# A three-layer graph network with feed-forward blocks: second layer three groups behind the first, a hidden group in an aggregate bank, residual and low part moved, loop written out

**Profiler page.** One profiled execution on the slowest core, in us unless ns is written; L12 is line 12 of the kernel. 1 busy time (PEld: TensorE's weight loads), 2 busy tenths in 40 slices (PEclk: granted clock), 3 DMA queues, 4 the chain that ended last, 5 costly groups with the idle time before them and its releaser, 6 DMA issues.

```text
span 2681.7 us, 51493 instructions
## 1 busy us (share of the span) xinstructions
PE 2435.0 (91%) x16007; PEld 1692.9 (63%) x16104; DVE 2120.2 (79%) x7192; ACT 2038.2 (76%) x4202; POOL 1682.6 (63%) x1617
## 2 busy tenths in 40 slices
PE   2799999999999999999999998999999999999962
PEld 2576666666666666666666666666666666666641
DVE  3777898878888887888878788888878889877753
ACT  2577878778787887778787787778887888878753
POOL 2365666657765676667765677656765667656662
PEclk9899999999999999999999999999999999999985
DMA  5111221123211231112211222112321122112110
GB/s 171 32 24 25 64 64 29 25 52 75 52 36 22 48 88 41 29 37 72 65 35 26 52 68 61 29 28 48 80 49 29 37 64 64 35 34 44 44 37 31
DMA packets 299321, 130.35 MB, mean 49 GB/s; under 512 B 210960, under 2 KB 297744, under 8 KB 299024
## 3 DMA queue, kind: packets, MB, share of 16 engines
q1 hardware_dynamic: 299024, 126.81, 20.1%
HBM read 59.66 MB, written 16.78 MB: 29 GB/s over the span
## 4 chain that ended last, share of the span: by engine, by line
PE 53%; ACT 23%; DVE 13%; issue 9%; POOL 1%; SPq 1%; DMA 1%; DVEq 0%; another core or an unknown queue 0%; ACTq 0%; POOLq 0%
PE psH L441 21%; PE psY L455 20%; PE psG L424 5%; ACT e L565 4%; ACT L572 3%; ACT L565 3%; DVE nhl L668 3%; ACT psH L572 3%; ACT ghi L572 3%; DVE glo L684 2%; ACT nhl L616 2%; PE psT L411 2%; PE psT L418 2%; ACT le L565 2%; PE psT L511 2%
## 5 line engine op out<-in xcount | busy, mean ns | idle before, releaser
L455 PE MATMUL psY<-w2h,ghi 128*128 128x256 f16 x3072 | 839.4, 273 | 91.7 <-DVE glo L684 76.9
L455 PE MATMUL psY<-w2h,glo 128*128 128x256 f16 x3072 | 838.2, 273 | 0.0
L455 PE MATMUL psY<-w2l,ghi 128*128 128x256 f16 x3072 | 838.1, 273 | 0.0
L572 ACT ACTIVATE ghi<-psH,b1col 128x512 f16<-128x512 f32 x768 | 529.2, 689 | 392.3 <-PE psH L441 380.6
L684 DVE TENSOR_TENSOR glo<-psH,ghi 128x512 f16<-128x512 f32 x768 | 526.6, 686 | 280.7 <-ACT psH L572 276.8
L441 PE MATMUL psH<-hth,w1h 128*128 128x512 f16 x1536 | 583.4, 380 | 17.9 <-issue 8.6
L441 PE MATMUL psH<-htl,w1h 128*128 128x512 f16 x1536 | 583.4, 380 | 0.0
L441 PE MATMUL psH<-hth,w1l 128*128 128x512 f16 x1536 | 583.3, 380 | 0.0
L572 ACT ACTIVATE psH<-psH,b1col 128x512 f32<-128x512 f32 x768 | 507.7, 661 | 0.0
L455 PEld LDWEIGHTS psY<-w2h,ghi 128*128 128x128 f16 x3072 | 300.4, 98 | 232.8 <-DVE glo L684 135.7
L455 PEld LDWEIGHTS psY<-w2l,ghi 128*128 128x128 f16 x3072 | 300.9, 98 | 89.4 <-issue 0.3
(11 more groups left out here) (93 smaller groups left out, 4398.3 us busy)
## 6 DMA issues: line engine op xcount, KB each, us to landing
xin<-in_x_dram SPq DMA_DIRECT2D x32, 512.0 KB, 3.8
x<-in_x_dram SPq DMA_DIRECT2D x32, 512.0 KB, 5.0
out_dram<-ob SPq DMA_DIRECT2D x32, 512.0 KB, 2.9
adjin<-in_adj_dram SPq DMA_DIRECT2D x32, 256.0 KB, 3.9
adj<-in_adj_dram SPq DMA_DIRECT2D x32, 256.0 KB, 3.0
glo<-in_L_gnn_W_dram SPq DMA_DIRECT2D x3, 1024.0 KB, 5.0
ghi<-in_L_gnn_W_dram SPq DMA_DIRECT2D x3, 1024.0 KB, 5.3
hth<-nhl SPq DMA_TRANSPOSE x96, 3.0
```

What stands on the lines that cost most here:

```text
L455: last = pe.matmul(psY[b // 2][:, b % 2 * D:(b % 2 + 1) * D], g[:, c, b * P:(b + 1) * P], w[:, l, c, :], start=(c == 0 and n == 0 and b % ...
L572: last = act.activation(dst, psH[hid(k, m)][:], ACT.Gelu, bias=b1col[:, layer(k), m:m + 1], scale=1.0 / WSCALE)
```

**Old kernel.**

| what | value |
|---|---|
| time, median of 3 runs | 2684.66 us (2683.17 to 2686.67) |
| profiled execution: time, span | 2684.3 us, 2681.7 us |
| TensorE (PE) busy | 2435.0 us, 91% |
| VectorE (DVE) busy | 2120.2 us, 79% |
| ScalarE (ACT) busy | 2038.2 us, 76% |
| GpSimd (POOL) busy | 1682.6 us, 63% |
| chain that ended last, by engine | PE 53%, ACT 23%, DVE 13%, issue 9% |
| first layer of a group, six matmuls, in the chain | 1.29 us |
| second layer of a group, twelve matmuls, in the chain | 1.31 us |

**Task.**

```python
# first network: 3 layers
for l in range(3):
    scores = leaky_relu(x @ w[l, :d] + (x @ w[l, d:]).T + b[l])
    attn = softmax(where(adj + eye > 0, scores, -inf))
    h = layernorm(x + attn @ x, g1[l], beta1[l])
    ff = gelu(h @ W1[l] + b1[l]) @ W2[l] + b2[l]      # 256 -> 1024 -> 256
    x = layernorm(h + ff, g2[l], beta2[l])
# second network: one attention layer on relu(layernorm(.))
hw = g @ W.T
e = leaky_relu(hw @ a1 + (hw @ a2).T)
out = elu(softmax(where(adj == 0, -1e9, e)) @ g)
```

**Modification.** The second layer of a group runs three steps behind its first (`LAG2 = 3`), so three groups of a stage fall into the next. The sixth group (`MG = 5`) has the aggregate bank `psG[0]` as its bank; the seven others take the three `psH` banks in turn, and `turn` and `before` count whose bank is free. The residual on VectorE stands behind the maxima of step 2, its wait on TensorE is split by bank, ScalarE's second normalization stands in step 5, and the low part of `nhl` behind the fifth `glo`. All iterations are written out.

```diff
 HB = 3
+MG = 5
+LAG2 = 3
 SLOTS = 4
...
-    def hid(k, m):
-
-        return (k * MF + m) % HB
+    def turn(it, k, m):
+
+        return (it * PER + k) * (MF - 1) + m - (m > MG)
+
+    def before(it, k, m):
+
+        n, i = divmod(turn(it, k, m) - HB, MF - 1)
+        return n * MF + i + (i >= MG) + 1
...
-        for k in range(FIRST, 2 * PER):
-            window(k // PER if k >= 0 else 0, k % PER if k >= 0 else k)
-        with eng.Fori(2, ITERS - 1) as it:
+        for k in range(FIRST, 0):
+            window(0, k)
+        for it in range(ITERS - 1):
             for k in range(PER):
...
         psT = bank("psT")
+
+
+        def hid(it, k, m):
+
+            return psG[0] if m == MG else psH[turn(it, k, m) % HB]
...
             def ffn1(it, k, m):
+                bank = hid(it, k, m)
                 l, h = layer(k), k % 2
                 if m == 0:
                     pe.wait_ge(hth_in, stage(it, k, 16, 16))
                     pe.wait_ge(htl_in, stage(it, k, 16, 16))
                     if isinstance(it, int) and it == 0 and k % SLOTS == 0:
                         pe.wait_ge(w_ok, 2 * l + 2)
-                if m >= HB or has(it, k - 1):
-                    pe.wait_ge(g_ok, stage(it, k, MF, m + 1 - HB))
+                if m == MG:
+                    if has(it, k + 1):
+                        pe.wait_ge(n_ok, stage(it, k + 1, 1, 1))
+                elif before(it, k, m) > 0:
+                    pe.wait_ge(g_ok, before(it, k, m))
                 n = 0
                 for c in range(KD):
                     for w, t in ((w1h, hth), (w1h, htl), (w1l, hth)):
-                        last = pe.matmul(psH[hid(k, m)][:], w[:, l, c, m * P:(m + 1) * P], t[h][:, c, :],
+                        last = pe.matmul(bank[:], w[:, l, c, m * P:(m + 1) * P], t[h][:, c, :],
                                          start=(n == 0), stop=(n == 3 * KD - 1))
...
                 l = layer(k)
-                if c == 0 and has(it, k - 1):
-                    pe.wait_ge(r_ok, stage(it, k - 1, 2, 2))
                 pe.wait_ge(g_ok, stage(it, k, MF, c + 1))
                 for b in range(GB):
+                    if c == 0 and b % 2 == 0 and has(it, k - 1):
+                        pe.wait_ge(r_ok, stage(it, k - 1, 2, 1 + b // 2))
                     for n, (g, w) in enumerate(((ghi, w2h), (ghi, w2l), (glo, w2h))):
...
                         aggregate(pts, xs[(k + 1) % SLOTS], agg_ps)
-                    if step < 2 and has(it, k - 1):
-                        ffn2(it, k - 1, MF - 2 + step)
+                    if step < LAG2 and has(it, k - 1):
+                        ffn2(it, k - 1, MF - LAG2 + step)
                     if step == 1 and has(it, k + 2):
...
                         turn_probs(e1, pt_ps)
-                    if step >= 2 and has(it, k):
-                        ffn2(it, k, step - 2)
+                    if step >= LAG2 and has(it, k):
+                        ffn2(it, k, step - LAG2)
...
                 act.wait_ge(ffn1_ps, stage(it, k, MF, m + 1))
-                for dst in (ghi[:, m, :], psH[hid(k, m)][:]):
-                    last = act.activation(dst, psH[hid(k, m)][:], ACT.Gelu, bias=b1col[:, layer(k), m:m + 1],
+                bank = hid(it, k, m)
+                for dst in (ghi[:, m, :], bank[:]):
+                    last = act.activation(dst, bank[:], ACT.Gelu, bias=b1col[:, layer(k), m:m + 1],
                                           scale=1.0 / WSCALE)
...
                                        yb[:].rearrange("p b (c d) -> p b c d", d=P), ACT.Copy).then_inc(n_hi, 1)
-                    if step == 4 and has(it, k - 1):
+                    if step == 5 and has(it, k - 1):
                         act.wait_ge(ln2_small, stage(it, k - 1, 4, 4))
...
                 dve.wait_ge(gelu_ok, stage(it, k, MF, m + 1))
-                dve.tensor_tensor(glo[:, m, :], psH[hid(k, m)][:], ghi[:, m, :], ALU.subtract).then_inc(g_ok, 1)
+                dve.tensor_tensor(glo[:, m, :], hid(it, k, m)[:], ghi[:, m, :], ALU.subtract).then_inc(g_ok, 1)
...
                         second_half(it, k, q, 0)
-                    if step == 1 and has(it, k - 1):
-                        residual(it, k - 1)
                     if step == 2 and has(it, k + 2):
                         dve.wait_ge(kink_ok, stage(it, k + 2, 1, 1))
                         scores_and_max(rl, vv, nmax).then_inc(max_ok, 1)
+                    if step == 2 and has(it, k - 1):
+                        residual(it, k - 1)
                     if step == 3 and has(it, k - 1):
...
                         last.then_inc(n_ok, 1)
-                    if step == 4 and has(it, k + 1):
-                        dve.wait_ge(n_hi, stage(it, k + 1, 1, 1))
-                        dve.tensor_tensor(nhl[:, 1].rearrange("p c b d -> p b c d"),
-                                          yb[:].rearrange("p b (c d) -> p b c d", d=P),
-                                          nhl[:, 0].rearrange("p c b d -> p b c d"), ALU.subtract).then_inc(n_lo, 1)
                     if step == 5 and l1 and phase == 0:
...
                         gelu_parts(it, k, step)
+                    if step == 4 and has(it, k + 1):
+                        dve.wait_ge(n_hi, stage(it, k + 1, 1, 1))
+                        dve.tensor_tensor(nhl[:, 1].rearrange("p c b d -> p b c d"),
+                                          yb[:].rearrange("p b (c d) -> p b c d", d=P),
+                                          nhl[:, 0].rearrange("p c b d -> p b c d"), ALU.subtract).then_inc(n_lo, 1)
```

More of the change, by code:

```diff
@@ L59, in graph_networks_kernel @@
     LAG1 = PER - 2
-    assert L == 3 and PER * MF % HB == 0 and ITERS >= 4
+    assert L == 3 and MF == 8 and ITERS >= 4
     LAST = 3 * GROUPS + LAG1 + 2
```

**Effect.** Run time went up by 2.8%.

The changed kernel takes 2758.63 us (median of 4 runs, 2756.69 to 2759.2) against 2683.91 us for the kernel before on the same chip: ratio 1.0278, interval 1.0265 to 1.0291. It is about 75 us slower, where 2622 us was forecast.

A forecast was written before the change was run, and what follows sets the result against it. TensorE was busy about 2270 of 2380 us, so better order could return at most about 110 us. Gains of 77, 20 and 9 less 48 gave 58 us, plus 5 for maxima: 2622 us, range 2585 to 2664.

The forecast's parts named there:

- 77 us of `glo` waits: TensorE's second feed-forward layer waiting for VectorE's `glo`: 76.7 us in 95 waits, to go with the layer three groups behind.
- 20 us for restarts after stalls: TensorE: an estimated 20 us gained for the restarts after 95 stalls.
- 9 us for the loop: TensorE where the loop turns: four waits of about 2 us, 8.6 us, taken as gained by writing the loop out.
- 48 us for `yb`: TensorE at the sixth group, until `yb` leaves its bank: about 1.6 us new wait in some 30 third stages, given back.
- 5 us for earlier maxima: VectorE's maxima, now ahead of the residual: 5 us more gain allowed for their coming earlier.
- the sixth group's bank also frees the first layer from `glo`: TensorE's first layer: the bank for the sixth group frees it from `glo`; no separate size given.
- The residual: Behind the maxima, only about half a microsecond before its bank is used again, so TensorE's 10 us of waits stay.
- the strongest way to a slower kernel: Residual behind maxima stalls the first group of 96 stages over 1 us more, about 2700 us; slower overall had chance 0.09.

**Why the prediction was wrong.**

- **The main cause: the low part behind the fifth `glo`.** The low part (`nhl[:, 1]`) is what the next stage's second transpose, into `htl`, reads. The change put VectorE's instruction that forms it behind the `glo` of the fifth group, and the prediction's sum has no term for this move: it stood at nothing. With the low part put back alone the changed kernel took 2677.4 us instead of 2758.6, 81 us less; with that instruction alone moved in the kernel before, that kernel took 2737.8 us instead of 2684.6, 53 us more. Ahead of the fifth `glo` the low part waited only for ScalarE's copy of the high part. Behind it, it waits for the fifth gelu as well, and so for TensorE's own fifth group.
- **It costs on two paths.** One is the landing: its transpose is issued 4.5 us behind the high part's instead of 2.1, and lands after TensorE has reached the next stage. These are 64.7 us of waits in 63 stages, shown as "issue", and 27.7 us with the low part put back. When the two matmuls that read it ran last of the six, 0.86 us later, 41 us came back. The other is VectorE's order: the second network's statistics and `ea` stand behind the low part, ScalarE's `ob` behind `ea`, and TensorE may not use `psT` before. This wait was 50.4 us with the low part late and 8.2 us with it put back.
- **The gain was counted as if waits that go leave nothing behind.** The forecast was 77 us of `glo` waits, 20 us for restarts after stalls and 9 us for the loop, less 48 us for `yb`, plus 5 us for earlier maxima: about 63 us. The changed kernel with the low part put back, which has every other part of the change, gained 6 us. Its waits for `glo` (76.7 us) and at the turns of the loop (8.6 us) did go, but 51.5 us for `yb` and 27.7 us for the transpose stand in their place, which leaves 6 us. A TensorE that doesn't wait for `glo` is at the next stage sooner. The low part was in its old place there, but it took longer (median 2.40 us, 1.96 before), and its transpose was issued 2.8 us behind the high part's, 2.1 before. No run shows the 20 us for restarts: TensorE was busy for 2436.9 us in that kernel and for 2435.0 before. No run shows the 5 us for the maxima by themselves. Of the 137 us between 2622 and 2759 us, the low part is 81 and this missing gain about 56.
- **Right: the sixth group's bank also frees the first layer from `glo`.** With the low part put back alone no wait for `glo` was left. With low part and normalization put back and the sixth group back among the three `psH` banks, the kernel took 2656.6 us, 27 us less than before. Waits for `glo` of 44.3 us stood there before the first layer, which needs a free bank, where 76.7 us had stood before the second.
- **Right: the bank's new wait.** About 1.6 us in each of some 30 stages, 48 us, was forecast; the trace shows 48.5 us in 30 waits, nearly all of 1.7 us. But that was not its price. Putting the sixth group back among the `psH` banks, with nothing else changed, made the changed kernel 28.5 us slower (2787.2 us): the wait went over to the late transpose, and TensorE was busy for 22 us longer. With the low part in its old place, the same step together with the normalization's made the kernel 21 us faster (2656.6 against 2677.4 us); which of the two did it was not measured.
- **Right: the loop.** The four waits of about 2 us where the loop turns, 8.6 us, have no counterpart; the longest wait called "issue" is now 1.7 us, and all of those are landings.
- **The residual** was said to keep its 10 us, and a stall of over 1 us more per stage there was named as the strongest way to a slower kernel. Its waits fell to 1.1 us in the changed kernel and were 8.8 us with the low part put back, under a tenth of a microsecond per stage. The kernel became slower, but not that way.
- **The normalization in a later step** costs nothing in the changed kernel: with it put back alone, the kernel took 2758.6 us, the same.

**What to carry to other kernels.**

Price every instruction that a change moves, also the one that seems to go along: follow it to its last reader, through the transfer behind it, and compare its landing with when the consumer will be there after the change, not before it. A wait that is removed speeds its engine up only until the next thing it needs, so add up the slack of the next two or three hand-overs before booking the whole wait. An instruction put behind a step that itself waits for the engine it feeds will be late whenever that engine is.

**What the runs showed of the hardware.**

Behind a long wait TensorE can run slower for a while. Busy time, by stretch, in the changed kernel; the last columns are granted clock, share of the transfer engines and GB/s.

```profile
core 0: us, PE busy (x) PEld busy (x) DVE busy (x) ACT busy (x) POOL busy (x), PEclk, DMA share, GB/s
1336.00:1340.00 4.00, 3.46 (x22) 1.96 (x20) 3.85 (x13) 1.26 (x3) 2.67 (x3) 1.00 0.35 66
1340.00:1344.00 4.00, 1.41 (x7) 1.25 (x8) 2.42 (x9) 2.39 (x5) 3.57 (x4) 0.80 0.00 0
1344.00:1348.00 4.00, 4.00 (x21) 2.75 (x20) 4.00 (x19) 1.32 (x3) 1.95 (x5) 0.78 0.00 0
1348.00:1352.00 4.00, 4.00 (x29) 2.89 (x28) 3.85 (x15) 4.00 (x9) 1.07 (x4) 1.00 0.02 4
```

The first of TensorE's instructions behind the wait:

```profile
1342.59 1.09 PE L430 MATMUL psT<-ident,e 128*128 128x128 f32 x4 [3.13 <-ACT ob L644]
```

From 1336 to 1340 us the granted clock is 1.00, that is 2.4 GHz. TensorE then stands still for 3.13 us until 1342.59, and from 1340 to 1348 the mean is 0.80 and 0.78, so part of that time is at 1.2 GHz; the four turns at 1342.59 took 1.09 us together, and those at 1260.47, after a wait of 1.40 us, 0.63 us. By 1348 it is 1.00 again. The Trainium skill, TensorE: Matmul & The Clock Gate, section HAM oscillation, describes that a wait between two stretches of matmuls can throttle the array, so that the next one starts cold; the trace agrees. Such stretches are few: the mean from 180 to 2560 us is 1.00 before and after the change. They do not account for the changed kernel's 11 to 15.5 us of extra busy time, either. With the low part put back the mean granted clock of the whole execution is the same 0.976, and TensorE is busy for 2436.9 us instead of 2450.5; where these microseconds come from stays open. With the sixth group's bank put back the mean is 0.956, and TensorE is busy for 22 us more than in the changed kernel, which fits; no run isolated it.

The low part is also a long instruction with a length that varies. In the kernel before, in the changed one, and in the changed one with the low part put back (shortest, median and longest in ns):

```profile
L790 DVE TENSOR_TENSOR nhl<-yb,nhl x92: 1226/1964/3323, 184.9 to 2550.0; 128x1024 f16<-128x1024 f32 x92
```

```profile
L843 DVE TENSOR_TENSOR nhl<-yb,nhl x91: 1215/2484/3289, 189.8 to 2606.2; 128x1024 f16<-128x1024 f32 x91
```

```profile
L807 DVE TENSOR_TENSOR nhl<-yb,nhl x96: 1226/2401/3416, 90.8 to 2546.4; 128x1024 f16<-128x1024 f32 x96
```

In the changed kernel at 1202 us it took 3.10 us, beside a GpSimd instruction of 2.35 us; the first line is VectorE, the second GpSimd.

```profile
1202.30 3.10 DVE L843 TENSOR_TENSOR nhl<-yb,nhl 128x1024 f16<-128x1024 f32 x1
```

```profile
1201.96 2.35 POOL L957 TENSOR_TENSOR rb<-rb,rows 128x1024 f32<-128x1024 f32 x1
```

In the kernel before at 1269 us it was VectorE that took 1.23 us, and GpSimd 3.41 us.

```profile
1269.22 1.23 DVE L790 TENSOR_TENSOR nhl<-yb,nhl 128x1024 f16<-128x1024 f32 x1 [0.28 <-ACT nhl L616]
```

```profile
1269.26 3.41 POOL L940 TENSOR_TENSOR rb<-rb,rows 128x1024 f32<-128x1024 f32 x1
```

The one that began later waits until the other is done: 1201.96 + 2.35 is 1204.31, and from there VectorE's instruction lasts 1.09 us, a little less than its shortest of 1.22; 1269.22 + 1.23 is 1270.45, and from there GpSimd's lasts 2.22 us, a little less than the shortest of that instruction, 2.35 us. The Trainium skill, SBUF — State Buffer, section SBUF: two separate sides, says that of a VectorE instruction with two SBUF inputs and a GpSimd instruction that reads SBUF the one that starts first holds the shared ports for its whole length and the other is blocked; the trace agrees. It isn't the main cause: with the low part in its old place in the changed kernel the median is 2.40 us, hardly less than 2.48, and the time is still 81 us less. Moved late in the kernel before, its median fell to 1.70 us, and that kernel still took 53 us more.
